# Patch embedding in rows for all eight batches, spread over step 0, with transfers reordered

**Profiler page.** One profiled execution on the slowest core, in us unless ns is written; L12 is line 12 of the kernel. 1 busy time (PEld: TensorE's weight loads), 2 busy tenths in 40 slices (PEclk: granted clock), 3 DMA queues, 4 the chain that ended last, 5 costly groups with the idle time before them and its releaser, 6 DMA issues.

```text
span 336.6 us, 7320 instructions
## 1 busy us (share of the span) xinstructions
PE 296.6 (88%) x3024; PEld 263.9 (78%) x3024; DVE 182.9 (54%) x433; ACT 147.4 (44%) x282; POOL 128.4 (38%) x100
## 2 busy tenths in 40 slices
PE   4884997998899999999999799788969999999991
PEld 2573896887788788788878598666969999999990
DVE  2434377696897997987977956974110111101111
ACT  1158166476664756755665633242202222322220
POOL 6006335263465573763762560234500222012222
PEclk9999599999999999999999989999996999999998
DMA  7999600001002001011010010011249657560001
GB/s 234 266 329 419 273 3 3 2 0 23 2 1 42 8 6 43 2 16 33 0 30 20 19 20 11 11 35 43 34 115 336 221 201 261 187 220 20 22 12 30
DMA packets 17706, 29.90 MB, mean 89 GB/s; under 512 B 7449, under 2 KB 13702, under 8 KB 15626
## 3 DMA queue, kind: packets, MB, share of 16 engines
q1 hardware_dynamic: 9858, 25.21, 22.8%
q0 software_dynamic: 7040, 2.92, 4.0%
q10 hardware_dynamic: 776, 1.30, 1.1%
HBM read 23.46 MB, written 5.98 MB: 87 GB/s over the span
## 4 chain that ended last, share of the span: by engine, by line
PE 51%; DVE 14%; DMA 9%; issue 8%; ACT 7%; POOL 6%; SPq 4%; POOLq 1%; DVEq 0%; ACTq 0%
PE ps L231 45%; DMA table<-rows,slot 5%; ACT qsg L706 4%; DVE uT L977 3%; DMA wrs<-in_wr 2%; POOL table L1437 2%; SPq L184 2%; PE ps L327 2%; DVE PAs L1070 1%; PE ps L264 1%; ACT nl L706 1%; DVE st L1091 1%; PE ps L672 1%; POOL sT L1395 1%; PE ps L366 1%
## 5 line engine op out<-in xcount | busy, mean ns | idle before, releaser
L1437 POOL DMA_INDIRECT table<-rows,slot x16 | 33.4, 2085 | 31.5 <-issue 28.1
L1494 POOL DMA_INDIRECT out<-eDx,ix x16 | 15.4, 964 | 76.6 <-DVE ix L1358 62.1
L231 PE MATMUL ps<-gab,w1s 128*128 128x177 f32 x256 | 42.5, 326 | 0.8 <-issue 0.6
L1365 DVE SCALAR_TENSOR_TENSOR eDx<-ps,PAs 96x256 f32<-96x256 f32 (+1 forms) x16 | 7.0, 475 | 66.3 <-PE ps L672 66.3
L231 PEld LDWEIGHTS ps<-gab,w1s 128*128 128x128 f32 x256 | 41.3, 200 | 1.4 <-issue 1.4
L231 PE MATMUL ps<-ST,w2s 128*128 128x177 f32 x256 | 40.1, 313 | 0.0
L1395 POOL TENSOR_TENSOR sT<-cst,sf 128x712 f32<-128x712 f32 x8 | 16.4, 2048 | 60.8 <-ACT sf L706 60.8
L231 PEld LDWEIGHTS ps<-ST,w2s 128*128 128x128 f32 x256 | 38.6, 189 | 0.0
L231 PEld LDWEIGHTS ps<-QET,ST 64*89 64x89 f32 (+1 forms) x640 | 24.4, 148 | 8.7 <-DVE PAs L1070 4.4
L231 PE MATMUL ps<-QET,ST 64*66 64x66 f32 (+2 forms) x640 | 26.9, 231 | 4.5 <-DVE PAs L1070 3.2
L706 ACT ACTIVATE ST<-ps 128x354 f32<-128x354 f32 x32 | 14.9, 466 | 27.2 <-PE ps L231 27.2
(11 more groups left out here) (140 smaller groups left out, 625.4 us busy)
## 6 DMA issues: line engine op xcount, KB each, us to landing
w1s<-in_w SPq DMA_DIRECT2D x8, 1024.0 KB, 6.0
w2s<-in_w SPq DMA_DIRECT2D x8, 1024.0 KB, 7.0
table<-zero SPq DMA_DIRECT2D x1, 1560.0 KB, 13.3
PAs<-table SPq DMA_DIRECT2D x8, 195.0 KB, 4.3
w2s<-in_patches ACTq DMA_DIRECT2D x2, 441.0 KB, 9.1
w1s<-in_tok_w SPq DMA_DIRECT2D x2, 384.0 KB, 4.1
out<-rows SPq DMA_DIRECT2D x8, 89.0 KB
out<-rows SPq DMA_DIRECT2D x8, 88.0 KB
```

The lines of the kernel that those rows point to most:

```text
L231: return nc.tensor.matmul(o, lhsT, rhs, start=start, stop=stop)
L1365: x = nc.vector.scalar_tensor_tensor(out=yo[0:n, e % YB, t, :], in0=psB[0:n, 2, t * D:(t + 1) * D], scalar=er[0:n, e, t, C_PROB:C_PROB + 1 ...
L1437: nc.gpsimd.indirect_dma_start(out=table, out_offset=bass.IndirectOffsetOnAxis(ap=slot[:, par, t:t + 1], axis=0), in_=rows[:, par, t, :], ...
L1494: nc.gpsimd.indirect_dma_start(out=out_rows, out_offset=bass.IndirectOffsetOnAxis(ap=ix[0:n, e, t:t + 1], axis=0), in_=yo[0:n, e % YB, t, ...
```

**Old kernel.**

- median of 3 runs: 337.46 us
- profiled execution, its own time: 338.86 us
- span in the profile: 336.6 us
- mean granted TensorE clock, share of full speed: 0.965
- busy: PE, PEld, DVE, ACT, POOL: 88%, 78%, 54%, 44%, 38%
- chain that ended last: PE 51%, DVE 14%, DMA 9%, issue 8%, ACT 7%, POOL 6%

**Reference program.**

```python
h = patches(x) @ W.T + b                 # 8 batches, 49 patches of 768 numbers -> 256
h = concatenate([h, txt], axis=1)        # 49 + 128 = 177 tokens a batch
h = h + attn(layernorm(h))               # gated slot attention, 8 heads, 64 slots, key size 32
h = h + ffn(layernorm(h))                # 8 experts, top 1, 177 tokens each, 256 -> 1024 -> 256

# attn: q, k = silu(x Wq), silu(x Wk); v = x Wv; log_f = log_sigmoid(x Wf1 Wf2); s = 1 - exp(log_f)
# two recurrences over the tokens, then the gate sigmoid(x Wg1 Wg2), a head norm, and Wo
```

**Modification.** All eight batches are embedded in rows, as four pairs of six matmuls each. Pairs 0 and 1 come first, pair 2 after the key and query projections of batch 0, pair 3 after its second query-key product. VectorE adds the bias and writes the rows from PSUM; the turned embedding, its bias on ScalarE, the transposes and ScalarE's copies go. The constants are loaded in two parts, the transfers are issued in another order, and the masks, the scaling of Wo and the centring of the router move on VectorE. Six matmuls on ones run before the first pair, their results unused.

```diff
+EMB = (C, B0, C, C)
+WAKE = 6
 # sync engine: order of the transfers
+            load_text(slice(0, 2), sem["near_text"])
+            sp.dma_start(cst[:, 0:TABLES], consts[:, 0:TABLES]).then_inc(sem["const_in"], 16)
+            sp.dma_start(xpat[:, 1], patches[0]).then_inc(sem["pair_in"][0], 16)
             sp.dma_start(wfg[:, :, :], wfg1).then_inc(sem["wts_front"], 16)
...
+            for n in range(2, PAIRS):
+                sp.dma_start(xpat[:, n], patches[n - 1]).then_inc(sem["pair_in"][n - 1], 16)
+            load_text(slice(2, B), sem["text_in"])
...
+            sp.dma_start(cst[:, TABLES:CONST_COLS], consts[:, TABLES:CONST_COLS]).then_inc(sem["tables_in"], 16)
...
-            sp.wait_ge(sem["embT_ps"], KD)
+            sp.wait_ge(sem["emb_ps"], PAIRS)
             for e in range(WB):
                 sp.dma_start(w1s[:, e], w1[e]).then_inc(sem["w1_in"][e], 16)
 # tensor engine
+            def wake():
+                pe.wait_ge(sem["ones_set"], 1)
+                for _ in range(WAKE):
+                    mm(ps[:, F1, 0:2 * R], keep[:, 0, 1:1 + P], keep[:, 1, :])
+            def embed(n):
+                if n > 1:
+                    pe.wait_ge(sem["img"], 4 * n - 6)
                 for part in range(2):
+                    if n == 0:
+                        pe.wait_ge(sem["emb_in"][part], 16 * (2 + part))
+                    elif part == 0:
+                        pe.wait_ge(sem["pair_in"][n - 1], 16)
                     for k in range(part * KP // 2, (part + 1) * KP // 2):
+                        x = mm(ps[0:PAIR, EMB[n], 0:D], xpat[:, n, k, :], tokw[:, k, :], k == 0, k == KP - 1)
                 x.then_inc(sem["emb_ps"], 1)
...
             def fill():
-                embed_near()
-                embed_rest(0)
-                embed_rest(1)
+                wake()
+                embed(0)
+                embed(1)
                 turn_xn(0)
-                turn_embeddings(0)
-                turn_embeddings(1)
                 project_fg(0)
-                turn_embeddings(2)
-                values(0)
                 forget_gates(0)
                 gate(0)
-                router_mean()
+                values(0)
                 project_kq(0)
+                embed(2)
                 qk_products(0, 0)
                 turn_slots(0)
                 qk_products(0, 1)
+                embed(3)
                 turn_xn(1)
...
                 turn_u(0, 1)
+                router_mean()
                 values(1)
 # scalar engine
             def fill():
                 rstd1(0)
-                embedding_bias(0)
+                keep_xnT(0)
+                keep_fgT(0)
                 rstd1(1)
-                embedding_bias(1)
-                keep_xnT(0)
-                keep_images(0)
-                keep_images(1)
-                keep_fgT(0)
-                keep_images(2)
-                rstd1(2)
-                keep_v(0)
                 forget(0)
                 gate_exp(0)
-                gate_sigmoid(0)
+                keep_v(0)
                 sigmoid_kq(0)
                 decays(0)
+                gate_sigmoid(0)
+                rstd1(2)
 # vector engine
             def fill():
                 add_bias(0)
+                hidden_stats(0)
                 add_bias(1)
-                hidden_stats(0)
                 first_layernorm(0)
                 hidden_stats(1)
+                add_bias(2)
+                add_bias(3)
+                set_masks()
+                first_layernorm(1)
+                running_sums(0)
+                hidden_stats(2)
+                silu_kq(0)
+                add_bias(4)
+                add_bias(5)
+                mask_P(0, 0)
                 scale_wo()
-                first_layernorm(1)
-                hidden_stats(2)
-                centre_router()
-                running_sums(0)
-                silu_kq(0)
-                mask_P(0, 0)
                 mask_P(0, 1)
+                add_bias(6)
+                add_bias(7)
                 decay_scores(0, 0)
...
-            dve.wait_ge(sem["const_in"], 16)
```

More of the change, by code:

```diff
@@ L16 @@
 PAIR = 64 + IMG
-REST = (B - 2) * IMG
+PAIRS = B // 2
 TXT = 128
@@ L51 @@
 _at = 0
-for _name, _w in (("ident", P), ("tri", R), ("before", R), ("ones", R), ("rev", 2 * E), ("real", 2 * E), ("full", 2 * E),
-                  ("first", E), ("far", 2), ("tok", 2), ("lneps", 1), ("zero", 1), ("one", 1), ("headmean", P), ("avg", P), ("iota", CAP)):
+for _name, _w in (("ident", P), ("tri", R), ("first", E), ("far", 2), ("tok", 2), ("lneps", 1), ("zero", 1), ("one", 1),
+                  ("before", R), ("ones", R), ("rev", 2 * E), ("real", 2 * E), ("full", 2 * E),
+                  ("headmean", P), ("avg", P), ("iota", CAP)):
     CONST[_name] = (_at, _at + _w)
@@ L56 @@
 CONST_COLS = _at
+TABLES = CONST["before"][0]
 B0, B1, B2, B3, F0, F1, F2, C = range(8)
-PAIRED = "emb_in rest_in table_io h1_stored".split()
-RINGS = {"rows_in": E, "out_rows": YB, "w1_in": WB, "w2_in": WB}
-SEMS = """near_ps img01 near_text const_in wts_front wts_v wts_g wts_kq wts_back text_in table_clear zero_set pads_set embT_ps embT emb_ps img_kept wo_scaled
+EMB = (C, B0, C, C)
+WAKE = 6
+PAIRED = "emb_in table_io h1_stored".split()
+RINGS = {"pair_in": PAIRS - 1, "rows_in": E, "out_rows": YB, "w1_in": WB, "w2_in": WB}
+SEMS = """emb_ps img near_text const_in tables_in wts_front wts_v wts_g wts_kq wts_back text_in table_clear zero_set ones_set pads_set wo_scaled
  stats1 mv1 ln1 rstd1 xn xnT_ps xnT fg_ps fgT f_ps f_exp f_ln f_sig s G Dx ek eDx ST S_ps S
@@ L68, with program @@
  go_dispatch wr_mean wr_centred near_xf near_oh go_scatter far_in xe_rows xeT_ps xeT hid_ps hid ye_ps yeT yb_ps yout idx""".split()
-def program(nc, near, patches, txt, tok_w, tok_b, bias_row, wq, wk, wv, wfg1, wf2, wg2, wo, norm_w, wr, w1, w2, consts, out):
+def program(nc, near, patches, txt, tok_w, bias_row, wq, wk, wv, wfg1, wf2, wg2, wo, norm_w, wr, w1, w2, consts, out):
     with ExitStack() as ctx:
@@ L87, in program @@
         cst = sb("cst", [P, CONST_COLS])
-        bias = sb("bias", [P, KD])
         wqs, wks, wvs, wos = (sb(n, [P, KD, D]) for n in ("wqs", "wks", "wvs", "wos"))
@@ L94, in program @@
         wrs = sb("wrs", [P, KD, E])
-        embT = sb("embT", [P, KD, REST]); biasr = sb("biasr", [IMG, D])
+        biasr = sb("biasr", [IMG, D])
         w1s = sb("w1s", [P, WB, KD, F]); w2s = sb("w2s", [P, WB, KF, D])
@@ L99, in program @@
         w2flat = w2s[:, :, :, :].rearrange("p a k f -> p (a k f)")
-        xpat = w2flat[:, 0:KP * REST].rearrange("p (k t) -> p k t", k=KP)
-        xnear = w2flat[:, KP * REST:KP * (REST + PAIR)].rearrange("p (k t) -> p k t", k=KP)
+        xpat = w2flat[:, 0:PAIRS * KP * PAIR].rearrange("p (n k t) -> p n k t", n=PAIRS, k=KP)
         h = sb("h", [R, B, 2, D])
@@ L178, in _, with load_text @@
             text = txt.rearrange("b t d -> t b d")
-            for n in range(2):
-                of = slice(2 * n, B if n else 2)
-                done = sem["text_in" if n else "near_text"]
+            def load_text(of, done):
                 sp.dma_start(h[IMG:R, of, 0, :], text[0:R - IMG, of]).then_inc(done, 16)
@@ L184, in _ @@
                 sp.dma_start(h[N - R:R, of, 1, :], text[TXT:TXT + 1, of]).then_inc(done, 16)
-                if n == 0:
-                    sp.dma_start(cst[:, :], consts).then_inc(sem["const_in"], 16)
+            load_text(slice(0, 2), sem["near_text"])
+            sp.dma_start(cst[:, 0:TABLES], consts[:, 0:TABLES]).then_inc(sem["const_in"], 16)
+            sp.dma_start(xpat[:, 1], patches[0]).then_inc(sem["pair_in"][0], 16)
             sp.dma_start(wfg[:, :, :], wfg1).then_inc(sem["wts_front"], 16)
@@ L189, in _ @@
             sp.dma_start(wf2s[0:DK, :], wf2).then_inc(sem["wts_front"], 16)
+            sp.dma_start(wg2s[DK:2 * DK, :], wg2).then_inc(sem["wts_g"], 16)
             sp.dma_start(wvs[:, :, :], wv).then_inc(sem["wts_v"], 16)
-            sp.dma_start(wg2s[DK:2 * DK, :], wg2).then_inc(sem["wts_g"], 16)
             sp.dma_start(wks[:, :, :], wk).then_inc(sem["wts_kq"], 16)
             sp.dma_start(wqs[:, :, :], wq).then_inc(sem["wts_kq"], 16)
+            for n in range(2, PAIRS):
+                sp.dma_start(xpat[:, n], patches[n - 1]).then_inc(sem["pair_in"][n - 1], 16)
+            load_text(slice(2, B), sem["text_in"])
             for dst, src in ((wos[:, :, :], wo), (nw[:, :], norm_w), (wrs[:, :, :], wr)):
                 sp.dma_start(dst, src).then_inc(sem["wts_back"], 16)
+            sp.dma_start(cst[:, TABLES:CONST_COLS], consts[:, TABLES:CONST_COLS]).then_inc(sem["tables_in"], 16)
             sp.dma_start(table.rearrange("(c p) d -> p c d", p=P), zero[:, :].unsqueeze(1).to_broadcast([P, ZROWS, COLS])
                          ).then_inc(sem["table_clear"], 16)
-            sp.wait_ge(sem["embT_ps"], KD)
+            sp.wait_ge(sem["emb_ps"], PAIRS)
             for e in range(WB):
@@ L231, in mm @@
```

(52 more changed lines are left out.)

**After the run.** Change in run time: -2.1%.

The changed kernel takes 333.05 us (median of 10 runs, 328.15 to 336.73), beside 337.35 us for the kernel before (10 runs, 334.53 to 343.73). The ratio is 0.979, with a 95% interval of 0.973 to 0.985: faster, but whether by over 2% stays open, since the interval lies on both sides of that mark.

The account below looks back on a forecast made before the run. The prediction took one serial chain, not TensorE's total work, to bound the span where the change acts: 337.5 - 6.5 (shift) - 2 (clock) - 0.5 (woken first product) = 328.5 us, range 322.5 to 334.5.

Parts of the forecast that it names:

- early start: Batch 0's chain: the forget gate's first exponential was to start near 16.2 us instead of 24.66, about 8 us earlier.
- the constants' landing with the masks made of them: Head of the kernel: VectorE idles until constants land at 12.24 us; the small part should land by about 10 us.
- the turned embedding behind which the first transpose stood on TensorE: TensorE works on it until 17.96 us; pair 1 replaces it, taking 2.9 us and ending near 12.7 us.
- Pairs 2 and 3: Batch 0 on TensorE, 2.9 us each: pair 2 free, pair 3 costing about 1.6 us before slot scores near 32 us.
- the term that failed: First slot scores on TensorE: filling the idle stretch before them wins back perhaps half of some 4 us at clock 0.50.
- the whole shift: From the first slot scores on: the earlier start, 6.5 us in the sum, should reach the end of the kernel.
- the old order then follows: After the first slot scores: the work keeps its former order, so the shift of 6.5 us should reach the end.
- The woken first product: First product on TensorE, now 4.86 us: waking it was to save 0.5 us.
- the stated way to a slower kernel: Late pairs and text hold VectorE and TensorE, clock falls also under pair 3: about 338 us; slower by over 2% 0.04.

**Why the prediction was right in its direction and too large in its size.**

**Main cause.** The changed kernel is faster because the chain of batch 0 starts earlier: the forget gate's first exponential at 16.87 us instead of 24.66. That 7.79 us is there before the clock falls in either kernel, while TensorE's busy time is 1.0 us larger than before. Kernels with a part of the early start gain a part: with the exponential 1.34 us earlier the time was 336.80 us, with 3.64 us earlier 334.70, with the whole 7.79 us 333.05, beside medians of 337.23 to 337.60 for the old kernel. The order holds only roughly, since with 6.73 us earlier four runs gave 330.41 us, at a higher mean clock.

The rival, that the gain is the stretch at half clock that the change spares, does not carry the whole. With that stretch taken out of the old kernel by idle matmuls alone, the time was 335.60 us beside 337.23, and in the trace the 3.01 us won at batch 1 were lost by batch 3, when the clock fell later. With idle matmuls in the changed kernel's waits it was 327.43 us. The clock has a share all the same: among the runs at a mean granted clock of 0.952 to 0.956 the changed kernel took 335.77 us in the mean (five runs) and the old kernel 338.35 (nine runs of later sessions), 2.6 us apart, where the medians of all are 4.3 us apart.

**What makes the start earlier.** The forecast named two links: the constants' landing with the masks made of them, and the turned embedding behind which the first transpose stood on TensorE. The first counted for little. With the constants whole again and the masks first, the exponential started at 17.12 us, 0.25 us later, which is within scatter (two traces of the same start lay 0.62 us apart); with the constants parted in the old kernel the first bias came 3.18 us earlier, but the exponential only 1.34 us, at 23.32 us, and the time was 336.80 us beside 337.60, no difference that the runs separate. The second was right. In that same kernel TensorE was in the turned embedding until 16.39 us, and the transpose stood behind it. With all four pairs at the head of the changed kernel, the exponential started at 21.02 us, so keeping pairs 2 and 3 out of the head is worth 4.15 us there. Putting the values back ahead of the forget gates cost 1.06 us. The shares need not add up. The transposes and ScalarE's copies that went with the turned embedding were not tried alone; what they are worth by themselves stays open.

**Why the parting of the constants added little.** The constants landed at 12.24 us in the old kernel, where 882 KB of patches ran beside them on the other queue; without those the whole constants landed at 9.10 us. The small part, 116 KB, took 7.1 us from issue to landing beside those patches in the old kernel, and 5.7 us in the changed one. So the patches were most likely the cause of the late landing, and the change removes them from that queue with or without the parting. The Trainium skill says on its page "DMA: Bandwidth & Descriptors", section "Queues, rings and completion order", that each DMA engine takes turns between the queues that have work for it. The landing times agree with that; they do not prove it, since the runs differ in more than the queue.

**Pairs 2 and 3.** They were forecast as free and as 1.6 us. Pair 2 ran from 21.42 us inside a wait that ended at 25.09 us; pair 3 put the scores at 31.32 us where their mask was there at 29.72 us. The scores were forecast for 32 us. This part was right, as far as the trace shows; no run left one of these pairs out.

**The clock, the term that failed.** The forecast added 2 us won back from the old slow stretch and let the whole shift, 8.5 us with it, reach the end. The stretch was indeed spared: the lead grew to 9.34 us at batch 1. The step that failed is the next one, that the old order then follows and the lead stays: the clock fell at 46 and at 73 us, and 4.45 us of the lead were gone at batch 3. With six idle matmuls in the waits ahead of those places the clock stayed full up to 184 us, the lead stayed at 8.84 us, and the kernel took 327.43 us. So the gain that was expected was there, and in the profiled execution half of it was turned into time at 1.2 GHz. The Trainium skill's page "TensorE: Matmul & The Clock Gate", section "HAM oscillation — how this bites in real kernels", describes a like turn: a long wait of TensorE lets its clock fall, and the matmuls behind the wait pay for it. The trace agrees in part: with work in the waits around 46 us, 1.71 us in 8 us, the fall did not come, but no one of these waits was long; the longest took 0.87 us.

**The sum.** Forecast 328.5 us, measured 333.05 us by the medians, inside the stated 322.5 to 334.5. The early start was sized well (8 us against 7.79), though the exponential was forecast for 16.2 us and came at 16.87: pair 1 waited for its patches until 10.37 us and ended at 13.22 instead of 12.7. The clock was forecast to give 2 us more, and it took 4.45 us in the profiled run, of which about 2 us came back later. The two profiled executions lie 6.67 us apart, the medians 4.3 us, so these shares are of one execution. How much the clock takes differs from run to run: the changed kernel took 328.15 us at a mean granted clock of 0.984 and 336.24 us at 0.952. The woken first product, 0.5 us in the forecast, ended at 9.44 us instead of 9.80, since its second half waited for a transfer until 7.89 us; no run left the waking matmuls out. Of the stated way to a slower kernel, late pairs and text and a falling clock, the first half did not occur: VectorE waited 0.53 us for the text, and its next work waited 2.38 us for ScalarE anyway. The clock did fall, but later than under pair 3.

**What to carry to other kernels.**

Find the first operation on which all later stages hang, and list on each in-order engine what stands ahead of it without being needed for it: moving two of four products behind it was worth 4.15 us at the start, with the total work unchanged. Then follow the lead batch by batch: where it shrinks while the order of work is the same, look at the granted clock there and at TensorE's waits just ahead. A slow stretch that is spared once can come back some microseconds later, so it is a gain only if the waits behind it are closed as well; and a transfer that lands late may be slow because of what runs beside it, not because of its size.

**What was not expected of the hardware.**

The clock fell with no wait of TensorE longer than 0.9 us near it: around the fall at 46 us it waited 0.84 and 0.87 us, and just ahead of the one at 73 us 0.88 us, among short matmuls. Six idle matmuls in the waits of two batches, about 3 us of work (12 instructions at 0.24 us), took away both falls. And at one core the mean granted clock of the same kernel ran from 0.952 to 0.984 between executions, with times from 336.24 to 328.15 us, which is more than the whole effect of the change.
